# One small GpSimd product of constants behind the loads of items 12 to 19

**Profiler page.** The page is one execution under the profiler, slowest core; times in us unless marked ns, Lnnn a source line. Parts: engine busy times, 40 slices in busy tenths (PEclk is TensorE's granted clock), DMA queues, the critical chain, the costliest instruction groups (busy, mean ns, idle before and its releaser), DMA issues.

```text
span 1305.4 us, 32145 instructions
## 1 busy us (share of the span) xinstructions
PE 1249.7 (96%) x12689; PEld 1234.5 (95%) x12689; DVE 1108.3 (85%) x1582; ACT 1101.8 (84%) x1802; POOL 427.3 (33%) x569
## 2 busy tenths in 40 slices
PE   6767997999999999999999999999999999999997
PEld 6667997999999999999999999999999999999996
DVE  7698977899989999899989999899989999899323
ACT  7895886888888888888888888888888888888885
POOL 1101105253342425253342425253342425243110
PEclk9997998999999999999999999999999999999998
DMA  9566574676658666676658666676658666672000
GB/s 231 109 137 130 105 131 81 131 132 122 128 107 154 115 130 120 132 130 122 128 108 154 113 131 119 133 129 123 126 111 154 112 130 120 134 128 60 2 17 9
DMA packets 64919, 153.10 MB, mean 117 GB/s; under 512 B 5312, under 2 KB 29952, under 8 KB 64768
## 3 DMA queue, kind: packets, MB, share of 16 engines
q0 software_dynamic: 36864, 134.23, 56.1%
q1 hardware_dynamic: 27904, 16.81, 5.1%
HBM read 281.02 MB, written 4.23 MB: 219 GB/s over the span
## 4 chain that ended last, share of the span: by engine, by line
PE 88%; issue 4%; ACT 3%; DVE 2%; DMA 2%; POOL 0%; SPq 0%; DVEq 0%; ACTq 0%; POOLq 0%
PE acc L869 70%; PE mb L855 17%; ACT s_sb L392 1%; DMA adj_sb<-in_adj_dram 1%; ACT mb L405 1%; DMA v<-in_x_dram 1%; ACT v L455 0%; ACT s_sb L463 0%; SPq L237 0%; DVE junk L600 0%; DVE p_sb L600 0%; POOL adj_sb L322 0%; DVE s_sb L611 0%; DVE v L595 0%; DVE t_sb L665 0%
## 5 line engine op out<-in xcount | busy, mean ns | idle before, releaser
L869 PE MATMUL acc<-v,p_sb 128*128 128x129 f32 x8192 | 1030.8, 279 | 0.8 <-ACT p_sb L418 0.8
L869 PEld LDWEIGHTS acc<-v,p_sb 128*128 128x128 f32 x8192 | 959.9, 193 | 1.1 <-ACT p_sb L418 1.1
L600 DVE CUSTOM_DVE_ANT_0 junk<-s_sb,brow 128x2048 bf16<-128x2048 bf16 x248 | 574.7, 2317 | 0.0
L665 DVE SCALAR_TENSOR_TENSOR t_sb<-a8row,nb,mb 128x512 f32<-128x512 f32 x448 | 331.9, 741 | 156.8 <-PE mb L855 155.9
L418 ACT ACTIVATE p_sb<-mb,pbias 128x512 f32<-128x512 f32 x576 | 386.4, 678 | 67.1 <-PE acc L869 62.1
L418 ACT ACTIVATE p_sb<-t_sb,bias 128x512 f32<-128x512 f32 x448 | 321.9, 719 | 106.5 <-DVE t_sb L665 86.8
L405 ACT ACTIVATE mb<-a8row,rbias 128x512 f32<-128x512 f32 x576 | 392.0, 681 | 0.0
L322 POOL DMA_DIRECT2D adj_sb<-in_adj_dram x256 | 138.6, 545 | 641.9 <-DVE s_sb L611 583.9
L855 PE MATMUL mb<-diag,s_sb 128*128 128x128 bf16 x4096 | 316.8, 220 | 17.2 <-ACT mb L405 9.8
L855 PEld LDWEIGHTS mb<-diag,s_sb 128*128 128x128 bf16 x4096 | 273.7, 98 | 27.0 <-ACT mb L405 14.0
L611 DVE TENSOR_SCALAR s_sb<-adj_sb 128x4096 bf16<-128x4096 bf16 x120 | 150.9, 1258 | 3.4 <-DMA adj_sb<-in_adj_dram 3.4
(11 more groups left out here) (121 smaller groups left out, 332.2 us busy)
## 6 DMA issues: line engine op xcount, KB each, us to landing
adj_sb<-in_adj_dram POOLq DMA_DIRECT2D x256, 512.0 KB, 6.9
v<-in_x_dram SPq DMA_DIRECT2D x8, 512.0 KB, 7.3
a8row<-a_rows_dram SPq DMA_DIRECT2D x16, 256.0 KB, 7.1
xb<-in_x_dram SPq DMA_DIRECT2D x16, 256.0 KB, 9.7
out_dram<-ob SPq DMA_DIRECT2D x15, 256.0 KB, 5.7
out_dram<-ob SPq DMA_DIRECT2D x2, 128.0 KB, 1.9
avec<-in_att_dram SPq DMA_DIRECT2D x2, 0.5 KB, 3.6
a_rows_dram<-tr_a SPq DMA_DIRECT2D x1, 32.0 KB, 6.5
```

The source lines that it names most:

```text
L600: V.tensor_tensor_reduce(product, mask_at(item // R, r), brow[:, k * QW:(k + 1) * QW], 1.0, -1.0, ALU.mult, ALU.max, pm[:, r, k:k + 1]).th ...
L665: V.scalar_tensor_tensor(t_sb[:, d % 3, :], a8row[:, b % 2 * BLK:b % 2 * BLK + BLK], nb8[:, j:j + 1], mb[g % BANKS][:, :], ALU.max, ALU.ad ...
L869: last = T.matmul(acc[:, c:c + DV], p_sb[:, g % 4, r * P:(r + 1) * P], v[:, j, :], start=(j == 0 and r % 2 == 0), stop=True, skip_group_ch ...
```

**Starting point.**

| | before |
|---|---|
| median of 3 runs | 1307.52 us (1306.26 to 1307.91) |
| the profiled execution | 1307.17 us, its span 1305.4 us |
| TensorE matmul busy | 1249.7 us (96%) |
| VectorE busy | 1108.3 us (85%) |
| ScalarE busy | 1101.8 us (84%) |
| GpSimd busy | 427.3 us (33%) |

**Computes.**

```python
h = jnp.maximum(_layernorm(x, axis=-1), 0.0)
x_tan = _logmap0(h)                      # 8192 x 128
wh1 = x_tan @ a[:D]; wh2 = x_tan @ a[D:]
e = leaky_relu(wh1 + wh2.T, 0.2)         # 8192 x 8192
attention = softmax(where(adj > 0, e, -9e15), axis=1)
out = x + _proj(_expmap0(attention @ x_tan))
```

**Modification.** GpSimd issues items 12 to 19, makes one product of two constants, 128 x 4 elements, into a part of `fs` that is written again before it is read, waits for it, and then issues items 20 to 23. Nothing else differs.

```diff
             G.partition_all_reduce(mxg[:, 0:3], mx[:, 0:3], P, RMAX).then_inc(mxg_ok, 1)
-            load(12, 12)
+            load(12, 8)
+
+            chain(G.tensor_tensor(fs[:, 1, :], con[:, C_HALF, :], con[:, C_HALF, :], ALU.mult))
+            load(20, 4)
             for b in range(NB):
```

**After the run.** Run time went down by 0.75%.

| | before | after |
|---|---|---|
| median | 1306.89 us (4 runs, 1306.05 to 1307.91) | 1297.45 us (4 runs, 1296.84 to 1298.25) |
| the profiled execution | 1307.17 us, its span 1305.4 us | 1297.11 us, its span 1295.3 us |
| TensorE matmul busy | 1249.7 us | 1246.2 us |
| GpSimd busy | 427.3 us | 447.1 us |

The kernel after takes 0.9925 of the time before, with a 95% interval of 0.9913 to 0.9938: 9.4 us less. Lines behind the change have moved down by three: L670 of before is L673 of after, L855 is L858, L869 is L872.

The account below looks back on a forecast made before the run. TensorE was taken to bound the kernel from about 130 us on; removing 7.12 us of idle time and 2.1 us of slow groups gave 1307.5 - 9.2 = 1298.3 us, between 1296.8 and 1300.2.

Parts of the forecast that it names:

- The sum: At TensorE's hole in row block 1: 7.12 us of idle time and 2.1 us of slow groups go, 9.2 us together.
- The added work costs nothing: Ahead of items 20 to 23: switch of 10.78 us and product of at most 1.6 us fit GpSimd's 21.84 us wait.
- The sum is there before VectorE asks: At L331, only the product is left: start near 187.7 us, sum near 191.5 us, VectorE asking at 192.4 us.
- The other way that the forecast named: Set-up doesn't last or delay is L331's own: 10.78 us stay, 1307.5 or some 1309 us; within 0.2% had chance 0.05.
- Nothing gives the gain back: Behind the hole, TensorE is full to the end, so the whole 9.2 us gain stays.
- VectorE waits for that chain: In block 1, VectorE waits 8.51 us before its reciprocal for GpSimd's chain from L331; ScalarE and TensorE stand behind it.
- a one-time return from the set-up of the all-reduce to that of ordinary operations: At L331: two MODIFY_POOL_CONFIG and 10.78 us read as GpSimd's one-time switch back from the all-reduce at L368.
- A size that was taken as fixed: The switch on GpSimd was put at 10.78 us also at its new place ahead of items 20 to 23.

**Why the prediction was right, and where it was not.**

**The cause, as measured.** The kernel runs one all-reduce over the partitions on GpSimd at 60 us. The first product of two tensors on GpSimd behind it, at each of the three places where it was tried, comes with two MODIFY_POOL_CONFIG instructions and a wait of some 7 to 11 us, called the switch here. Before, that product was the first of `empties` in block 1 (L331), whose turn came at 188 us; VectorE waited 8.51 us for it in program order, and TensorE, the engine that is otherwise busy without a break there, idled 7.12 us and then ran one pair of groups slowly. The change lets a product of constants pay the switch at 79.6 us, in 21.84 us in which GpSimd had nothing to issue. With the all-reduce replaced by a copy and no product added, the switch was gone and the kernel took 1297.73 us, as with the change (1297.45 us). With the small product ahead of the all-reduce the switch stayed at L331, and the kernel took 1306.94 us, as before.

**The sum: right.** The forecast was 9.2 us: 7.12 us of idle time and 2.1 us for the slow groups behind it (1.03 us in place of 0.61, 3.69 in place of 2.00). Measured were 9.4 us between the medians, and the interval of the ratio is 8.1 to 11.4 us of 1307. By the windows from 190 to 235 us, TensorE was busy 37.9 us before and 44.9 us after, 7.0 us more. That the slow stretch belongs to the hole is borne out: between 205 and 210 us, behind the 7.12 us in which TensorE stood idle, its granted clock was 0.53 before, near the lower of its two levels (1.2 and 2.4 GHz); after, where TensorE's matmuls have no wait, it is 1.00 from 200 to 220 us. The starts of TensorE's groups give the sum directly. Before, the last undisturbed pair ahead of the hole was

```profile
195.82 0.61 PE L855 MATMUL mb<-diag,s_sb 128*128 128x128 bf16 x8
196.26 2.00 PE L869 MATMUL acc<-v,p_sb 128*128 128x129 f32 x16
```

and the pair after the slow one started at 209.74 us, 13.92 us later; after the change the same two pairs start at 194.85 and 199.42 us, 4.57 us apart. That is 9.35 us, of which 0.3 us came back at 208.57 us, where one group took 0.89 us in place of 0.61. The two profiled spans differ by 10.1 us; 1.0 us of that lies ahead of the stretch (195.82 against 194.85 us), within the 1.4 to 1.9 us by which runs of these two kernels spread, and no cause is sought for it. The forecast time of 1298.3 us is 0.9 us above the measured one; 0.6 us of that is the time before, forecast from a median of 1307.52 us and measured at 1306.89 us.

**"The added work costs nothing": right, and because of the place.** The forecast had the switch and the product end near 94 us, inside the 21.84 us of idle time; they ended at 91.2 us. The product took 1.77 us, more than the "at most 1.6 us" of the forecast, which cost nothing there. Item 20 went out at 103.36 us after the change and at 103.28 us before. With the product put directly behind the all-reduce, where loads stood to be issued, ScalarE waited 10.5 us for a load (after the change 1.5 us) and VectorE 4.9 us for ScalarE, and the kernel took 1302.60 us.

**"The sum is there before VectorE asks": right, by 0.8 us.** L331 started at 187.05 us (forecast 187.7), the sum was there at 190.5 us (191.5), and VectorE came to its reciprocal at 191.36 us (192.4). The other way that the forecast named, that the switch doesn't last through the loads behind it or belongs to L331's own form of product, did not come true: a product of 128 x 4 paid it, and L331, of 128 x 516, started without a wait 98 us later.

**"Nothing gives the gain back": right.** The list of TensorE's waits from 130 to 1240 us has one line before, the 7.1 us, and none after; what came back is the 0.3 us told above.

**"VectorE waits for that chain": right, and now shown by itself.** While VectorE stood before its reciprocal, ScalarE had no scores from it, and TensorE waited for ScalarE (7.12 us). ScalarE's timeline before:

```profile
204.03 0.72 ACT L418 ACTIVATE p_sb<-t_sb,bias 128x512 f32<-128x512 f32 x1 [8.97 <-DVE t_sb L665]
```

With the switch left at L331 and VectorE asking two of its slots (4.6 us) later in block 1, VectorE's wait fell from 8.51 to 3.83 us and the time to 1302.01 us, though GpSimd waited 10.76 us as before. The rival that late loads starve the engines fails on the trace before, where from 130 to 1240 us no engine waits for a load of GpSimd.

**The step that was wrong.** I read the switch as "a one-time return from the set-up of the all-reduce to that of ordinary operations". Not every ordinary operation brings it: a memset at the same place ran in 0.12 us, brought no switch, and the kernel took 1307.47 us. Loads issued by GpSimd don't bring it either: in the kernel before, 30 of them lay between the all-reduce and that first product. Of the operations tried behind the all-reduce only the product paid. That the number held is luck in this point: the change happens to use a product. Had the change used a memset, the same argument would have forecast 1298 us, and missed by 9 us.

**A size that was taken as fixed.** I put the switch at 10.78 us wherever it stands. It was 9.96 us in the changed kernel and 6.89 us directly behind the all-reduce. The Trainium skill, page "GPSIMD Engine Reference", section "Instruction dispatch", says that `ModifyPoolConfig` can load code for GpSimd's cores at run time, and that the first call to freshly loaded code pays about 6 us more, with no instruction in the profile to show for it. This case's trace agrees on the kind: two MODIFY_POOL_CONFIG of 44 ns, and then 10.7 us that no instruction fills. On the size the measurement decides: 10.8, 10.0 and 6.9 us.

**What stays open.** Why the wait varies wasn't tried by itself. The shares of the DMA engines that were busy in it were 0.55 (10.7 us, before), 0.61 (9.9 us, after) and 0.26 (6.9 us, directly behind the all-reduce), so it may be that the code comes over engines that the loads occupy. In both long waits the loads take the first part alone: before, the engines were busy up to 194 us and at 0.00 from 195 to 198 us; after, busy up to 85 us and at 0.00 from 87 to 89 us. So some 4.5 us of each lay behind the loads. A link to the loads is argued from three waits that also differ in place, and not shown. Whether a copy or a select behind the all-reduce pays the switch wasn't tried either.

**What to carry to other kernels.**

An idle time that ends with nothing in the trace to release it, once in a program, right behind a MODIFY_POOL_CONFIG, was here the price of an all-reduce 127 us earlier: where one like it stands, look for the special operation ahead of it, and then for who waits behind it. If that is an engine on the path, pay the switch on purpose with one small instruction of the kind that will be needed, at a place where GpSimd has nothing to issue for longer than the switch takes; here such a place of 21.84 us ended 84 us ahead of the costly one. Then check in the trace that the switch went with it, because an instruction of another kind, such as a memset, leaves it where it was.

**What the runs showed of the hardware that was not expected.**

- The switch back is not brought by the next operation of GpSimd; of the kinds tried, only a product brought it: behind the all-reduce, 30 issues of loads and a memset of 0.12 us ran without a switch, and a product 118 us after that memset still came only after a wait of 10.74 us.
- The switch toward the all-reduce stands as early as the program order lets it: its two MODIFY_POOL_CONFIG ran at 44.9 us, directly behind the last load, while the all-reduce itself waited for VectorE until 60.2 us. They thus lie at the start of an idle time of 15.2 us that VectorE ended, and no delay of the all-reduce is seen. The two of the way back stood at the product and no earlier: before, at 187.8 us, behind 30 issues of loads.
- The same switch took 6.89 to 10.78 us, by where it stood.
